# A fused conv, bidirectional-Mamba and mixture-of-experts kernel: other positions for its side work in the static order of each engine

### What does this kernel compute?

```python
h = tok(x)                       # depthwise conv, stride 2, norm per clip, PReLU
h = h + mamba_both(layernorm(h)) # forward and reversed direction, averaged
h = h + moe(layernorm(h))        # 8 experts, the two most probable count

def _mamba_block(u, ...):        # once for each direction
    x, z = split(u @ in_w.T)
    x = silu(causal_conv4(x) + conv_b)
    dt, Bm, Cm = split(x @ xproj_w.T)
    delta = softplus(dt @ dt_w.T + dt_b)
    # for each token t, 128 channels d, 16 states n:
    h = exp(delta * A) * h + (delta * x) * Bm
    y = sum_n(h * Cm) + x * D
    return (y * silu(z)) @ out_w.T

def moe(xf):
    cw = top-2 probabilities of softmax(xf @ gate_w + gate_b), 0 elsewhere
    return sum over e of cw[e] * (gelu(xf @ W1[e] + b1[e]) @ W2[e] + b2[e])
```

### Which lines change?

Only the lists change: no instruction is added, dropped or made different in size. Cut to the entries that are spoken of below:

```diff
 BEFORE:
-  pe  ... ('brep', 1), ('dt', 0), ('dt', 1), ('brep', 2), ('brep', 3), ('brep', 0)
+  pe  ... ('brep', 1), ('dt', 0), ('dt', 1), ('brep', 2), ('brep', 0), ('brep', 3)
-  act ... ('conv', 0), ('gvar', 0), ('conv', 1), ('wdt',), ...
+  act ... ('conv', 0), ('gvar', 0), ('wdt',), ('conv', 1), ...
-  act ... ('spread', 0), ('bc', 0), ('spread', 2), ('cen', 1), ...
+  act ... ('spread', 0), ('spread', 2), ('bc', 0), ('cen', 1), ...
-  dve ... ('du', 0), ('du', 1), ('brep', 2), ('brep', 3), ('brep', 0)
+  dve ... ('du', 0), ('brep', 2), ('du', 1), ('brep', 0), ('brep', 3)
 BESIDE pe:
-  3: [('x', 2), ('z', 2), ('x', 3)],
-  4: [('z', 0), ('dt', 2), ('cen', 2), ('cen', 3), ('bc', 1), ('dt', 3), ('var', 2)],
+  2: [('var', 1), ('z', 2)],   3: [('x', 3)],   4: [('x', 2), ('z', 0), ('dt', 2)],
+  5: [('cen', 2), ('cen', 3), ('dt', 3), ('var', 2), ('sum', 0), ('bc', 1), ('z', 3)],
-  10: [('z', 4), ('z', 7), ('out', 0), ('x', 6), ('x', 7), ('z', 6), ('dt', 4)],
-  11: [('dt', 7)],
-  12: [('dt', 6), ('bc', 3), ('dt', 5), ('evar', 0), ('bc', 2)],
+  10: [('out', 0), ('x', 7), ('x', 6), ('z', 4), ('z', 6), ('z', 7), ('dt', 7), ('bc', 3)],
+  11: [('dt', 6), ('dt', 5), ('bc', 2), ('dt', 4)],
-  15: [('hid', 0, 6), ('logit', 0)],
-  17: [('sum', 3)],
+  14: [('evar', 0), ('logit', 0)],
+  15: [('hid', 0, 1), ('hid', 0, 6)],
+  16: [('sum', 3)],
-  23: [('exp', 0, 2), ('hid', 0, 0)],
-  24: [('trans', 0), ('logit', 1)],
+  23: [('hid', 0, 3), ('trans', 0), ('exp', 0, 2), ('hid', 0, 0)],
-  26: [('exp', 0, 1), ('exp', 0, 3), ('exp', 0, 0), ('hid', 1, 1), ('hid', 1, 6), ('hid', 1, 0)],
-  28: [('out', 2), ('hid', 1, 5), ('base', 0), ('hid', 1, 4), ('hid', 1, 3)],
+  26: [('exp', 0, 3), ('exp', 0, 0), ('hid', 1, 6), ('hid', 1, 1), ('out', 2), ('hid', 1, 0)],
+  27: [('hid', 1, 5)],   28: [('base', 0)],
-  30: ... ('exp', 2, 3), ('trans', 3), ('exp', 3, 0), ('exp', 3, 1), ('base', 2), ('spr', 3, 0) ...
+  30: ... ('trans', 3), ('base', 2), ('spr', 3, 0), ('spr', 3, 2), ('spr', 3, 1), ('exp', 3, 1) ...
 BESIDE act:
-  8: [..., ('dt', 4), ('dt', 7), ('dt', 6), ('bc', 3), ('dt', 5), ('evar', 0), ('bc', 2)],
+  8: [..., ('dt', 7), ('dt', 6), ('bc', 3), ('bc', 2), ('dt', 5), ('dt', 4)],
+  9: [('evar', 0)],
-  16: [('exps', 0)],
+  18: [('exps', 0)],
 BESIDE pool:
-  8: [('du', 3), ('un', 3)],   11: [('eun', 0), ('du', 4)],   19: [('du', 6), ('eun', 1)],
+  8: [('un', 3)],   9: [('du', 3)],   11: [('du', 4)],   12: [('eun', 0)],
+  18: [('du', 6)],   20: [('eun', 1)],
 BESIDE dve, DMAS: gatings 0 shifted by up to two steps, gate 2 from (13, 2) to (14, 1),
 gate 3 from (18, 3) to (19, 3); writes and reads of scratch in the order of the new jobs
```

More of the change, by code:

```diff
@@ L72 @@
         ('var', 0), ('warm', 529), ('mean', 1), ('warm', 531), ('warm', 344), ('gvar', 1), ('x', 0), ('x', 1),
-        ('brep', 1), ('dt', 0), ('dt', 1), ('brep', 2), ('brep', 3), ('brep', 0)],
-    'act': [('conv', 0), ('gvar', 0), ('conv', 1), ('wdt',), ('cen', 0), ('var', 0), ('gvar', 1), ('x', 0), ('x', 1),
-        ('dt', 0), ('dt', 1), ('spread', 0), ('bc', 0), ('spread', 2), ('cen', 1), ('spread', 1), ('spread', 3),
+        ('brep', 1), ('dt', 0), ('dt', 1), ('brep', 2), ('brep', 0), ('brep', 3)],
+    'act': [('conv', 0), ('gvar', 0), ('wdt',), ('conv', 1), ('cen', 0), ('var', 0), ('gvar', 1), ('x', 0), ('x', 1),
+        ('dt', 0), ('dt', 1), ('spread', 0), ('spread', 2), ('bc', 0), ('cen', 1), ('spread', 1), ('spread', 3),
         ('var', 1)],
@@ L78 @@
     'dve': [('conv', 0), ('conv_w', 1), ('mean', 0), ('conv_w', 0), ('prelu', 0), ('conv', 1), ('mean', 1), ('un', 0),
-        ('prelu', 1), ('brep', 1), ('du', 0), ('du', 1), ('brep', 2), ('brep', 3), ('brep', 0)],
+        ('prelu', 1), ('brep', 1), ('du', 0), ('brep', 2), ('du', 1), ('brep', 0), ('brep', 3)],
 }
@@ L82 @@
     'pe': {
-        0: [('du', 0), ('spread', 0), ('bc', 0), ('spread', 2), ('cen', 1), ('du', 1), ('spread', 1)],
+        0: [('du', 0), ('spread', 0), ('spread', 2), ('bc', 0), ('cen', 1), ('du', 1), ('spread', 1)],
         1: [('spread', 3)],
-        2: [('var', 1)],
-        3: [('x', 2), ('z', 2), ('x', 3)],
-        4: [('z', 0), ('dt', 2), ('cen', 2), ('cen', 3), ('bc', 1), ('dt', 3), ('var', 2)],
-        5: [('sum', 0)],
-        7: [('z', 3), ('z', 1)],
-        8: [('x', 4), ('z', 5), ('x', 5), ('wo',), ('var', 3), ('sum', 1)],
@@ L91 @@
-        10: [('z', 4), ('z', 7), ('out', 0), ('x', 6), ('x', 7), ('z', 6), ('dt', 4)],
-        11: [('dt', 7)],
-        12: [('dt', 6), ('bc', 3), ('dt', 5), ('evar', 0), ('bc', 2)],
+        2: [('var', 1), ('z', 2)],
+        3: [('x', 3)],
+        4: [('x', 2), ('z', 0), ('dt', 2)],
+        5: [('cen', 2), ('cen', 3), ('dt', 3), ('var', 2), ('sum', 0), ('bc', 1), ('z', 3)],
[4 rows of a table added]
         13: [('sum', 2)],
-        15: [('hid', 0, 6), ('logit', 0)],
-        17: [('sum', 3)],
+        14: [('evar', 0), ('logit', 0)],
@@ L97 @@
+        15: [('hid', 0, 1), ('hid', 0, 6)],
+        16: [('sum', 3)],
         19: [('hid', 0, 4), ('out', 1)],
-        20: [('sum', 4), ('evar', 1), ('hid', 0, 5)],
-        21: [('hid', 0, 1), ('hid', 0, 2)],
-        22: [('hid', 0, 7), ('hid', 0, 3)],
-        23: [('exp', 0, 2), ('hid', 0, 0)],
-        24: [('trans', 0), ('logit', 1)],
-        25: [('sum', 5)],
-        26: [('exp', 0, 1), ('exp', 0, 3), ('exp', 0, 0), ('hid', 1, 1), ('hid', 1, 6), ('hid', 1, 0)],
-        28: [('out', 2), ('hid', 1, 5), ('base', 0), ('hid', 1, 4), ('hid', 1, 3)],
@@ L106 @@
[L106 to L113, removed]
+        20: [('sum', 4), ('evar', 1), ('hid', 0, 2)],
@@ new lines @@
+        21: [('hid', 0, 7)],
+        22: [('hid', 0, 5)],
+        23: [('hid', 0, 3), ('trans', 0), ('exp', 0, 2), ('hid', 0, 0)],
+        24: [('logit', 1), ('sum', 5)],
+        25: [('exp', 0, 1)],
+        26: [('exp', 0, 3), ('exp', 0, 0), ('hid', 1, 6), ('hid', 1, 1), ('out', 2), ('hid', 1, 0)],
+        27: [('hid', 1, 5)],
+        28: [('base', 0)],
+        29: [('hid', 1, 3), ('hid', 1, 2), ('hid', 1, 4), ('hid', 1, 7), ('evar', 2), ('exp', 1, 3), ('sum', 6),
+            ('trans', 1), ('exp', 1, 2), ('exp', 1, 0), ('exp', 1, 1), ('logit', 2)],
@@ new lines @@
+        30: [('hid', 2, 4), ('hid', 2, 6), ('hid', 2, 2), ('hid', 2, 1), ('hid', 2, 5), ('hid', 2, 7), ('hid', 2, 0),
+            ('hid', 2, 3), ('sum', 7), ('trans', 2), ('out', 3), ('late',), ('evar', 3), ('exp', 2, 2), ('exp', 2, 0),
+            ('exp', 2, 1), ('base', 1), ('logit', 3), ('hid', 3, 1), ('hid', 3, 3), ('hid', 3, 5), ('exp', 2, 3),
+            ('hid', 3, 4), ('hid', 3, 0), ('hid', 3, 2), ('trans', 3), ('base', 2), ('spr', 3, 0), ('spr', 3, 2),
+            ('spr', 3, 1), ('exp', 3, 1), ('exp', 3, 0), ('exp', 3, 2), ('hid', 3, 6), ('hid', 3, 7), ('spr', 3, 3),
+            ('exp', 3, 3), ('base', 3)],
@@ L114 @@
     },
     'act': {
[L116 to L120, removed]
-        16: [('exps', 0)],
-        19: [('hid', 0, 6), ('hid', 0, 4), ('out', 1)],
-        21: [('evar', 1), ('hid', 0, 5), ('hid', 0, 1), ('hid', 0, 2), ('hid', 0, 3), ('hid', 0, 7), ('exp', 0, 2),
-            ('hid', 0, 0), ('trans', 0)],
@@ L125 @@
[L125 to L131, removed]
+        3: [('z', 2), ('x', 3), ('x', 2), ('z', 0), ('dt', 2), ('cen', 2), ('cen', 3), ('dt', 3), ('var', 2),
+            ('bc', 1)],
@@ new lines @@
+        6: [('z', 3), ('z', 1), ('x', 4), ('z', 5), ('wo',), ('x', 5), ('var', 3)],
+        8: [('out', 0), ('x', 7), ('x', 6), ('z', 4), ('z', 6), ('z', 7), ('dt', 7), ('dt', 6), ('bc', 3), ('bc', 2),
+            ('dt', 5), ('dt', 4)],
+        9: [('evar', 0)],
+        18: [('exps', 0)],
+        19: [('hid', 0, 1), ('hid', 0, 6), ('hid', 0, 4), ('out', 1)],
+        21: [('evar', 1), ('hid', 0, 7), ('hid', 0, 2), ('hid', 0, 3), ('hid', 0, 5), ('trans', 0), ('exp', 0, 2),
+            ('hid', 0, 0)],
@@ new lines @@
+        26: [('exp', 0, 0), ('exp', 0, 3), ('exp', 0, 1), ('exps', 1)],
+        27: [('hid', 1, 1), ('hid', 1, 6), ('out', 2), ('hid', 1, 0), ('hid', 1, 5), ('result', 0), ('hid', 1, 3),
+            ('hid', 1, 2), ('hid', 1, 4), ('hid', 1, 7), ('exp', 1, 3), ('evar', 2), ('trans', 1), ('exp', 1, 2),
+            ('exp', 1, 0), ('exp', 1, 1), ('hid', 2, 4), ('hid', 2, 6), ('hid', 2, 2), ('hid', 2, 1), ('hid', 2, 5),
+            ('hid', 2, 7), ('hid', 2, 0), ('hid', 2, 3), ('exps', 2), ('trans', 2), ('out', 3), ('evar', 3),
+            ('result', 1), ('exps', 3), ('hid', 3, 1), ('hid', 3, 4), ('hid', 3, 0), ('hid', 3, 3), ('hid', 3, 5),
+            ('trans', 3), ('hid', 3, 2), ('result', 2), ('spr', 3, 0), ('spr', 3, 2), ('spr', 3, 1), ('hid', 3, 6),
@@ L136 @@
         4: [('du', 2)],
-        8: [('du', 3), ('un', 3)],
-        11: [('eun', 0), ('du', 4)],
+        8: [('un', 3)],
+        9: [('du', 3)],
+        11: [('du', 4)],
+        12: [('eun', 0)],
         14: [('du', 5)],
-        19: [('du', 6), ('eun', 1)],
+        18: [('du', 6)],
+        20: [('eun', 1)],
         24: [('du', 7)],
@@ L150 @@
```

(36 more changed lines are left out.)

### What did one profiled run look like?

The page is one execution under the profiler, slowest core; times in us unless marked ns, Lnnn a source line. Parts: engine busy times, 40 slices in busy tenths (PEclk is TensorE's granted clock), DMA queues, the critical chain, the costliest instruction groups (busy, mean ns, idle before and its releaser), DMA issues.

```text
span 228.4 us, 2842 instructions; the slowest of 8 cores (221.5 to 228.4 us)
## 1 busy us (share of the span) xinstructions
PE 181.4 (79%) x772; PEld 88.4 (39%) x772; DVE 193.5 (85%) x264; ACT 151.6 (66%) x274; POOL 133.9 (59%) x67
## 2 busy tenths in 40 slices
PE   6499992976769799937393399949769999989994
PEld 3366331522325255305121144333224546336543
DVE  2785599999899999899999999999999969914651
ACT  3035799998397937890699639769872578623750
POOL 1000002698996977497847570999899958980000
PEclk9999999799999979995559559995995999999999
DMA  6820165933699900089949919708900006014000
GB/s 133 233 49 0 37 140 117 223 77 104 132 229 213 211 5 6 32 225 214 218 97 255 209 24 226 156 2 192 211 0 3 18 0 135 6 36 118 0 20 17
DMA packets 12509, 24.70 MB, mean 108 GB/s; under 512 B 2914, under 2 KB 9550, under 8 KB 12494
## 3 DMA queue, kind: packets, MB, share of 16 engines
q1 hardware_dynamic: 12350, 24.48, 47.8%
q10 hardware_dynamic: 144, 0.03, 0.1%
HBM read 22.36 MB, written 2.15 MB: 107 GB/s over the span
## 4 chain that ended last, share of the span: by engine, by line
PE 43%; ACT 22%; issue 17%; DVE 10%; DMA 4%; SPq 2%; DVEq 0%; ACTq 0%
PE ps_job L583 32%; ACT dec L911 12%; PE ps_du L583 6%; PE ps_b L583 5%; DVE ps_b L1081 4%; ACT L770 3%; DVE states L1097 3%; ACT dec L835 3%; DMA drep<-delta_scratch 2%; DMA hidden<-in_dtw 2%; SPq L495 1%; DVE states L1130 1%; ACT delta L776 1%; SPq L511 1%; ACT bc L776 1%
## 5 line engine op out<-in xcount | busy, mean ns | idle before, releaser
L1183 POOL TENSOR_TENSOR states<-states,bcrep 128x1500 f32<-128x1500 f32 (+1 forms) x33 | 106.0, 3226 | 19.5 <-DVE states L1097 11.9
L1097 DVE TENSOR_TENSOR_SCAN states<-dec,ps_b 128x750 f32<-128x750 f32 x64 | 106.5, 1696 | 1.2 <-ACT dec L911 1.2
L911 ACT ACTIVATE dec<-drep,decay 128x374 f32<-128x374 f32 x112 | 56.9, 594 | 14.6 <-DMA drep<-delta_scratch 12.6
L1081 DVE TENSOR_TENSOR ps_b<-ps_du,bcrep 128x750 f32<-128x750 f32 x64 | 57.2, 928 | 0.6 <-PE ps_du L583 0.4
L583 PE MATMUL ps_du<-du,w_sel_d 128*128 128x375 f32 x64 | 31.3, 578 | 23.5 <-DVE ps_b L1081 22.2
L583 PE MATMUL ps_job<-eun,w_w 128*128 128x375 f32 x54 | 22.4, 534 | 7.3 <-ACT hidden L776 5.8
L770 ACT ACT_TABLE_LOAD x21 | 26.9, 1283 | 1.1 <-PEq L1202 0.7
L583 PEld LDWEIGHTS ps_du<-du,w_sel_d 128*128 128x128 f32 x64 | 11.7, 208 | 37.8 <-issue 32.2
L583 PE MATMUL ps_job<-states,w_sum_n 128*32 128x375 f32 x256 | 25.3, 538 | 0.2 <-DVE states L1130 0.2
L1155 POOL TENSOR_TENSOR un<-cen,sq 128x377 f32<-128x377 f32 x3 | 3.0, 984 | 34.0 <-ACT sq L816 34.0
L776 ACT ACTIVATE hidden<-ps_job,w_cols 128x375 f32<-128x375 f32 x27 | 14.8, 573 | 6.8 <-PE ps_job L583 6.3
(11 more groups left out here) (135 smaller groups left out, 234.6 us busy)
## 6 DMA issues: line engine op xcount, KB each, us to landing
bcrep<-bc_scratch SPq DMA_DIRECT2D x60, 187.5 KB, 6.3
drep<-delta_scratch SPq DMA_DIRECT2D x28, 187.5 KB, 6.2
spread_w<-weight_scratch SPq DMA_DIRECT2D x6, 375.0 KB, 5.1
delta_scratch<-delta SPq DMA_DIRECT2D x7, 187.5 KB, 2.6
x_or_prod<-in_x SPq DMA_DIRECT2D x4, 187.5 KB, 4.0
w_w<-in_w SPq DMA_DIRECT2D x1, 512.0 KB, 6.0
bc_scratch<-bc SPq DMA_DIRECT2D x8, 46.9 KB, 4.3
out<-result SPq DMA_DIRECT2D x4, 93.8 KB
```

Of the source, the lines that this page charges most:

```text
L911: ins = act.activation(dec[:, step % DEC_SLOTS, k * T + 1:k * T + T], drep[:, n % 2, g, seg(r)], ACT.Exp, scale=decay[:, 1, at:at + 1])
L1081: v.tensor_tensor(ps_b[:, part].rearrange("p (a b) -> p a b", b=T), ps_du[:, step % 2, 0:T].unsqueeze(1).to_broadcast([P, NG // 2, T]), bc ...
L1097: v.tensor_tensor_scan(states[:, step % ST_SLOTS].rearrange(flat)[:, part][:, order], dec[:, step % DEC_SLOTS, r + i * half:r + i * half + ...
L1183: g.tensor_tensor(states[:, step % ST_SLOTS, part], states[:, step % ST_SLOTS, part], bcrep[:, n % 2, 1, part], ALU.mult).then_inc(weighte ...
```

### How long did it take before?

| what | value |
|---|---|
| time, median of 3 runs | 228.85 us (227.64 to 229.7) |
| profiled execution: time, span of the slowest core | 230.3 us, 228.4 us |
| spans of the 8 cores | 221.5 to 228.4 us |
| busy: PE, DVE, ACT, POOL | 181.4, 193.5, 151.6, 133.9 us |
| one scan half, DVE L1097 | 1696 ns, x64 |
| one multiplication by B, DVE L1081 | 928 ns, x64 |
| one decay, ACT L911 | 594 ns, x112 |
| one multiplication by C, POOL L1183 | 3226 ns, x33 |
| one expert matmul, PE `ps_job<-eun,w_w` | 534 ns per instruction, x54 |
| ScalarE table loads, L770 | 1283 ns, x21 |

### What happened to the run time?

Slower: a run takes 0.52% more time than it did.

The changed kernel takes 229.74 us (median of 20 runs) against 228.38 us (20 runs): a ratio of 1.0052, 95% interval 1.0028 to 1.0076. It is slower by half a per cent, not faster. (The medians are taken over all runs; the ratios leave out runs in which the cores of one die had a lower granted clock than those of the other and took longer.) The profiled execution took 230.17 us, with spans of 220.5 to 227.5 us on the 8 cores.

The account below looks back on a forecast made before the run. VectorE was taken as the bound through the 32 steps, at 5.3 us a step. From 228.85 us, 1.2 (decays), 0.3 (tail) and 0.3 (head) were taken off, giving 227.1 us, range 223.5 to 230.7.

Parts of the forecast that it names:

- the change can only touch VectorE's few waits, the head and the tail: 32 steps: VectorE is the bound at 5.3 us a step, which no reordering shortens, so only these can change.
- a way to a slower time, 230.9 us: Step 14: evar 0 does not fit, decays come late, another wait adds about 2 us beyond what is saved.
- The wait for decays, 1.2 us: VectorE's scan of step 13, 80 to 100 us: ScalarE's long list no longer delays its decays, about 1.2 us saved.
- ScalarE standing at the layer norm's variance (evar 0) ahead of the decays of step 14: ScalarE waits for TensorE's step 14; matmuls 2.4, activations 1.2, half the decays 1.2: 4.8 against 5.3 us, just fits.
- The gate's wait of 2.2 us at 186 us: VectorE's gate at about 186 us: the 2.2 us wait stays, as the sum needs GpSimd's last multiplication, done at 183.4.
- The head, 0.3 us: Ahead of the steps: one copy moved into a 0.3 us gap gains about 0.3 us.
- The tail, 0.3 us: After the steps: base 2 and the spreads directly follow the transpose, ahead of two expert jobs; 0.3 us gained.

### Why was the prediction wrong?

**The main cause of the outcome.** The change puts jobs of TensorE in front of jobs that VectorE needs soon, in two places. The sum of the first unit's states, which waits for GpSimd, now stands ahead of the matmuls that make B and C of clip 1. So B reaches ScalarE at 56.4 to 61.5 us instead of 51.9 to 53.8, and the multiplications of step 8 waited for its read in 5 of 8 cores, by 0.5 to 1.1 us. And the output projection of clip 2 (out 2), with a job of the experts behind it, stands ahead of the replication of `du` for step 28, which 3 of 8 cores waited for, by 1.0 to 2.05 us. In one of them out 2 itself ran at half the clock; in the other two the experts' job stood for 2.4 us waiting for ScalarE, and then it and the replication ran at half the clock. With these two orders undone and all else of the change kept, the kernel took 229.13 us where the changed one took 230.57 us beside it on the same chip, and both waits were gone in all cores. On a second chip both were gone too; one core there ran out 2 at half the clock and waited 1.75 us at a later gate for its sum instead.

How the loss divides between the two is not settled. On another chip, with lower clocks and without the changed kernel beside them, the ratio to the old kernel was 1.0006 (0.9962 to 1.0051) with only the first undone and 0.9982 (0.9947 to 1.0017) with only the second, and these overlap. With the first order alone put into the old kernel that one measured 1.1% slower (0.4 to 1.8%), but from three runs. The traces of the first pair give one hint: the new wait at step 28 (0.50 us per core) is about as large as the gate wait near 186 us that the old kernel had (0.54 us per core) and the changed one has not, so that of the added waits those for B (0.50 us at step 8, 0.33 at step 16) and the later first sums (0.4) are what is left.

**The step that failed.** The prediction held that the change can only touch VectorE's few waits, the head and the tail, and priced the old waits one by one. It never asked which waits the new order makes. The rows for that were at hand. On core 4 of the old kernel the four transfers of the read of B for step 8 were issued from 59.3 us, the last of them landed at 65.3 us, and the multiplications of step 8 began at 67.3 us: 2.0 us of slack. In the changed kernel the read was issued 5.8 us later. The prediction did name a way to a slower time, 230.9 us, near the level measured, but through ScalarE standing at a layer norm's variance, which no core at an ordinary clock showed. That the measured 229.74 us lies inside the stated range is no merit of the mechanism.

**The wait for decays, 1.2 us.** Predicted saved, and it is gone: the old kernel had it in two cores by 1.2 us and in a third, at another step, by 0.5 us, the changed one in none of 16 core records at an ordinary clock. The mechanism was right, the size was not. It was read from one core as if all had it; over the 8 cores it is 2.8 / 8 = 0.35 us. A wait that two cores in eight have is also hidden when another core sets the end. In cores with a mean granted clock near 0.80 the moved jobs cost something else: with one or both of the orders above undone, 12 of 14 such cores waited 0.3 to 1.6 us at step 12 for the replication of `du`, which stands behind the long row of projections, and still 0.3 us for the decays of step 13.

**ScalarE standing at the layer norm's variance (evar 0) ahead of the decays of step 14.** Predicted to fit with 4.8 us in a step of 5.3 us. It fitted in the changed kernel's 16 core records. In cores with a mean granted clock near 0.80 it did not: all 14 of them in the variants of the changed kernel waited, by 0.8 to 1.0 us. With the B and C job of clip 1 put back ahead of the sum, core 1 shows the variance at 102.38 us after 3.2 us of standing still, the decays after it, and the scan waiting:

```profile
102.38 0.57 ACT L867 ACTIVATE sq<-ps_job,w_cols 128x375 f32<-128x375 f32 x1 [3.20 <-PE ps_job L587]
...
103.50 4.09 ACT L915 ACTIVATE dec<-drep,decay 128x374 f32<-128x374 f32 x8
...
104.68 3.32 DVE L1101 TENSOR_TENSOR_SCAN states<-dec,ps_b 128x750 f32<-128x750 f32 x2 [0.96 <-issue]
```

The scan's own row names no releaser; that the decays ended it is read from their start 1.2 us earlier, two decays of 0.6 us. ScalarE did not take the decays first: it stood still for 3.20 us in front of the variance, and they came behind it. The Trainium skill, page "TensorE: Matmul & The Clock Gate", opening table, calls the queues of ScalarE, VectorE and GpSimd strict first-in first-out, and lets TensorE's reorder only so far as to pull weight loads ahead of matmuls. The traces agree: in the changed kernel ScalarE also stood 5.54 us before the eviction of B with decays next in its list, and in the rows shown no replication ran ahead of an output job that its list puts first.

**The gate's wait of 2.2 us at 186 us was to stay**, since GpSimd's three multiplications end at 183.4 us and the sum needs the last of them, however early TensorE is. Both the outcome and the reason missed: 2 of the old kernel's 8 cores had the wait, none of the changed kernel's, and it was TensorE that was late. The three multiplications are those of steps 26, 27 and 28, and the sum of that unit ends with step 27, whose multiplication was done at 173.38 + 2 x 3.34 = 180.1 us. The sum began only at 183.61 us, behind TensorE jobs that run without a break from 170.19 us. Core 0 of the old kernel:

```profile
171.46 1.61 PE L583 MATMUL ps_job<-h,w_plain_or_centred 64*128 64x375 f32 x2
173.01 2.87 PE L583 MATMUL ps_job<-yz,wo 128*128 128x375 f32 x4
...
183.61 2.73 PE L583 MATMUL ps_job<-states,w_sum_n 128*32 128x375 f32 x32
...
186.41 0.55 DVE L1108 TENSOR_TENSOR yz<-ps_job,sz 128x375 f32<-128x375 f32 x1 [2.17 <-PE ps_job L583]
```

Out 2 took 4.4 us here, at a granted clock of 0.55 from 170 to 175 us. Of the old kernel's 8 cores two ran out 2 so slowly, and these two are the ones with the gate's wait. Of 16 core records of the changed kernel four did, and these waited 2.0 to 2.1 us at step 28 and not at the gate. So the wait did not go away, it met VectorE at another place: where out 2 stands behind the replication a slow out 2 makes the sum late, and where it stands ahead of it, the replication. That is read from the traces of these cores; no run changed the clock alone.

**The head, 0.3 us.** Right, and slightly more: from the start of `du` to the first multiplication it is 26.90 - 23.90 = 3.00 us before and 28.14 - 25.56 = 2.58 us after (core 4 of both), 0.42 us, and the same in all 8 cores. It is small beside the scatter of what comes ahead of it: the first multiplication of single cores starts anywhere from 25.8 to 28.7 us.

**The tail, 0.3 us.** Predicted from earlier spreads (the jobs that copy the gate weights to the rows of the experts), and zero within what can be seen: 33.6 us from the last scan to the end in both. The spreads do start earlier, 2.0 us behind the transpose instead of 3.4, but the next hidden job starts 6.1 us behind it instead of 6.2, since TensorE runs the same jobs up to there.

**What stays open.** The kernel with both orders put back is no faster than the old one (0.9994), though it keeps the head's 0.4 us and has no wait for decays. Its trace shows what may stand against that: reads of B that come late at step 4 (4 of 8 cores, 0.7 to 1.0 us) and step 16 (4 of 8, 0.4 to 1.1 us), and sum 1 late at gate 1 (5 of 8, 0.7 to 1.0 us), none of which the old kernel had. The wait at step 4 is in 18 of 48 core records of the changed kernel and its variants and in none of 16 of the kernels with the old order ahead of the steps. That it comes from the B and C job of clip 0 standing behind a spread is only argued; no run tested that move alone.

### What carries over to other kernels?

When the entries of in-order lists are moved, price for every moved entry the first job behind it that the bound engine will need, with the slack between that job's landing and its use; the old waits are only half of the account. A job that waits for another engine (here a sum that waits for GpSimd) goes behind everything whose inputs are ready and which starts a chain of DMAs. And with 8 cores, list the waits of all of them: a wait that one core has is not a wait of the kernel, and one that comes with a low clock will come and go. Check too which of an engine's results a wait needs: here the second of three multiplications, not the last.

### What did the runs show of the hardware that was not expected?

Cores that run the same program side by side differ in their granted clock in the same stretch: from 160 to 170 us core 5 of the changed kernel had 0.59, core 4 had 1.00. The matmul pairs of the replication show it directly, 0.79 us at the full clock (2.4 GHz) and 1.46 us at half of it (1.2 GHz). The Trainium skill, page "TensorE: Matmul & The Clock Gate", Part 1, describes these two levels. The rows agree that a mean such as 0.59 is a mix of the two: it is made up of 0.68 from 160 to 165 us and 0.50 from 165 to 170. What the engine did before the fall in core 5: it stood idle for 2.07 us, until 162.21 us, for an expert's eviction.

```profile
162.21 2.87 PE L587 MATMUL ps_job<-eun,w_w 128*128 128x375 f32 x4 [2.07 <-ACT x_or_prod L780]
```

Core 4 had 1.00 until 170 us and 0.68 from 170 to 175 us: it stood idle for 2.44 us, until 172.29 us, and then ran two pairs at half the clock. Cores 3 and 6 stood idle at the same job for 1.9 us and kept 1.00. These are single cases, and no run tested what makes the clock fall.
